# A mixture-of-experts stage with one sum instead of two, its adds released by SyncE, and the power taken for two blocks at once

### What does this kernel compute?

```python
scores = xt @ gate_w                              # xt: 4096 tokens x 256
ew, ei = jax.lax.top_k(scores, 2)
ew = jax.nn.softmax(ew, axis=-1)
wE = ...                                          # the weight of each token for each expert
h = jax.nn.gelu(jnp.einsum('td,edf->etf', xt, w1) + b1[:, None, :], approximate=False)
o = jnp.einsum('etf,efd->etd', h, w2) + b2[:, None, :]
y = _layernorm(xt[None, :, :] + o, ln_g[:, None, :], ln_b[:, None, :])
out = jnp.einsum('et,etd->td', wE, y)             # added to x
```

### Which lines change?

Every block is added into `out`. A third row of the block map holds, for block n, the count that the semaphore of the block before must have reached: that block n-1 has landed, or, where n-1 belongs to the same expert and so holds other tokens, that block n-3 has. SyncE loads this value behind each fetch, waits for it and signals `may_add`; GpSimd waits for that signal instead of for block n-2 itself. The second sum, its clearing and its joining are gone. The power is taken for two blocks in one instruction at every second step, and the normalising and the add of a block come one step later.

```diff
-                if not more:
-                    for n in range(N // P + 1):
-                        sp.dma_start(acc_dram[n * P:(n + 1) * P, :], y_dram[N:N + P, :]).then_inc(acc_clear, 16)
...
+            step(nc.vector.tensor_scalar(second[:], starts[:], float(P), None, ALU.add))
+            step(nc.vector.tensor_tensor(second[:], by_block(first), second[:], ALU.is_ge))
+            step(nc.vector.tensor_tensor(second[:], second[:], mine[:], ALU.mult))
+            step(nc.vector.tensor_reduce(same[:], second[:], AX.X, ALU.add))
+            step(nc.vector.scalar_tensor_tensor(out=same[:], in0=first[:], scalar=3.0 * P, in1=same[:], op0=ALU.is_ge, op1=ALU.mult))
+            step(nc.vector.tensor_scalar(chain_i[:], chain_i[:], -2, None, ALU.bitwise_and))
+            step(nc.vector.tensor_scalar(chain[:], chain_i[:], 8.0, None, ALU.mult))
+            step(nc.vector.scalar_tensor_tensor(out=map_f[:, 2:3], in0=same[:], scalar=-16.0, in1=chain[:], op0=ALU.mult, op1=ALU.add))
...
+    def other_experts_landed(sp, i, n):
+
+        if not isinstance(i, int) or n > 0:
+            k = slice(n, n + 1) if isinstance(i, int) else bass.ds(i * U + n, 1)
+            sp.wait_ge(added[(n - 1) % 2], sp.value_load(block_map[0:1, 2, k], min_val=16, max_val=M // 2 * 16))
+        sp.sem_inc(may_add, 1)
+
+    def wait_pair(engine, i, n):
+
+        count = i * (U // 2) + n // 2 + 1
+        if not isinstance(i, int) or count > 0:
+            engine.wait_ge(scale_ready, count)
...
                 wait_landed(sp, i, s + AHEAD - U)
                 fetch(sp, i, s + AHEAD)
+                if s >= 1 or not isinstance(i, int):
+                    other_experts_landed(sp, i, s - 1)
...
-                nc.gpsimd.tensor_tensor(scale[:, n % 4:n % 4 + 1], scale[:, n % 4:n % 4 + 1], half_neg[:, 0:1], ALU.pow).then_inc(scale_ready, 1)
+                nc.gpsimd.tensor_tensor(pair, pair, half_neg[:, 0:2], ALU.pow).then_inc(scale_ready, 1)
...
                 wait(pool, y_ready, i, n + 1)
-                wait_landed(pool, i, n - 2)
+                wait(pool, may_add, i, n + 1)
                 apart(pool)
-                nc.gpsimd.indirect_dma_start(out=sums_dram[n % 2], out_offset=bass.IndirectOffsetOnAxis(ap=table[:, n % U, 0:1], axis=0),
+                nc.gpsimd.indirect_dma_start(out=out, out_offset=bass.IndirectOffsetOnAxis(ap=table[:, n % U, 0:1], axis=0),
                                              in_=y_out[:, n % 4, :], in_offset=None, compute_op=ALU.add).then_inc(added[n % 2], 16)
...
-                if s >= 1 or later:
-                    deviation(i, s - 1)
-                if s >= 2 or later:
-                    add(i, s - 2)
+                if s % 2 == 0 and (s >= 2 or later):
+                    deviations(i, s - 1)
+                if s >= 3 or later:
+                    add(i, s - 3)
...
-            for n in range(NCH * B):
-                part = slice(n * CH, (n + 1) * CH)
-                pool.dma_start(out[part, :], acc_dram[part, :], accum_op=ALU.add, max_dma_last_dim=8192).then_inc(joined, 16)
-            pool.wait_ge(joined, NCH * B * 16)
...
-                if s >= 2 or later:
-                    normalise(i, s - 2)
+                if s >= 3 or later:
+                    normalise(i, s - 3)
```

More of the change, by code:

```diff
@@ L283, in build @@
     expert_id = place("expert_id", [P, E], F32)
-    block_map = place("block_map", [1, 2, BLOCKS + U], I32)
+    block_map = place("block_map", [1, 3, BLOCKS + U], I32)
     slot, entry = place("slot", [P, TOP, NT], U32), place("entry", [P, NT, TOP, 2], U32)
@@ L367, in build @@
     y_dram = nc.dram_tensor("moe_tokens", [N + P, C], F32).ap()
-    acc_dram = nc.dram_tensor("moe_second_sum", [N + P, C], F32).ap()
     slots_dram = nc.dram_tensor("moe_slots", [SLOTS, 2], U32).ap()
@@ L382, in build @@
     pre = [empty_ready, cleared, lo_dve, lo_pool, loaded, consts, whi, *wl.values(), mload, mdone, xh_full, xh_free]
-    acc_clear = sem("acc_clear")
     x_in, x_out, y4_out, xr_in, ctx_in = sem("x_in"), [sem(f"x_out{c}") for c in range(NCH)], sem("y4_out"), sem("xr_in"), sem("ctx_in")
@@ L407, in build @@
     expert_in, expert_high = [sem(f"expert_in{w}") for w in range(2)], sem("expert_high")
-    body = [acc_clear, x_in, *x_out, y4_out, xr_in, ctx_in, d_full, d_free, dve_step, pool_step, ln_stats, ln_rstd, ln_done, hi_done,
+    body = [x_in, *x_out, y4_out, xr_in, ctx_in, d_full, d_free, dve_step, pool_step, ln_stats, ln_rstd, ln_done, hi_done,
             qk_p1, qk_p2, qk_pieces, ones_in, v_ones, *qk_out, stack_in, quad_in, xk_p1, xk_p2, xk_pieces, xk_out, xk_in, xk_ones, v2_ones,
@@ L949, in _ @@
                 if not more:
-                    sp.wait_ge(acc_clear, (N // P + 1) * 16)
                     for w in range(2):
@@ L1545, in build, with moe @@
     batch(B - 1, False)
-    moe(nc, sem, place, overlay, moe_at, qs_at, ks_at, top, ident, half_neg, slot_base, expert_id, block_map, y_dram, acc_dram, slots_dram, w1, b1, w2, b2, ln_g, ln_b, out,
+    moe(nc, sem, place, overlay, moe_at, qs_at, ks_at, top, ident, half_neg, slot_base, expert_id, block_map, y_dram, slots_dram, w1, b1, w2, b2, ln_g, ln_b, out,
         psd, psa, psv, scatter, slots_out, expert_raw, expert_hi, expert_lo, list(wl.values()))
-def moe(nc, sem, place, overlay, moe_at, qs_at, ks_at, top, ident, half_neg, slot_base, expert_id, block_map, y_dram, acc_dram, slots_dram, w1, b1, w2, b2, ln_g, ln_b, out,
+def moe(nc, sem, place, overlay, moe_at, qs_at, ks_at, top, ident, half_neg, slot_base, expert_id, block_map, y_dram, slots_dram, w1, b1, w2, b2, ln_g, ln_b, out,
         psd, psa, psv, scatter, slots_out, expert_raw, expert_hi, expert_lo, load_sems):
@@ L1569, in moe @@
     y_out = place("y_out", [P, 4, C], F32)
-    st, mv = place("moe_st", [P, 2, 6], F32), place("moe_mv", [P, 2, 2], F32)
+    st, mv = place("moe_st", [P, 2, 6], F32), place("moe_mv", [P, 4, 2], F32)
     scale = place("moe_scale", [P, 4], F32)
     M = BLOCKS + U
-    b1_raw, b2_raw, b1_hi, b1_lo, b2_hi, b2_lo, zeros_f, cnt, cnt_i, ends, starts, at_row, first, over, mine, term, map_f, map_i = overlay(
+    b1_raw, b2_raw, b1_hi, b1_lo, b2_hi, b2_lo, zeros_f, cnt, cnt_i, ends, starts, at_row, first, over, mine, term, map_f, map_i, chain_i, chain, second, same = overlay(
         late_at, ("b1_raw", [E, FE], F32), ("b2_raw", [E, C], F32),
@@ L1578, in moe @@
         ("first", [P, 1], F32), ("over", [P, E], F32), ("mine", [P, E], F32), ("term", [P, E], F32),
-        ("map_f", [P, 2], F32), ("map_i", [P, 2], I32))
+        ("map_f", [P, 3], F32), ("map_i", [P, 3], I32),
+        ("chain_i", [P, 1], I32), ("chain", [P, 1], F32), ("second", [P, E], F32), ("same", [P, 1], F32))
     assert top[0] <= nc.sbuf_usable_end
@@ L1640, in _ @@
             sp.wait_ge(map_ready, 1)
-            for row in range(2):
+            for row in range(3):
                 sp.dma_start(block_map[0:1, row, :], map_i[0:M, row:row + 1]).then_inc(b_moved, 16)
-            sp.wait_ge(b_moved, 6 * 16)
+            sp.wait_ge(b_moved, 7 * 16)
             sp.wait_ge(tab_in0, 32)
@@ L1649, in _ @@
                            allow_small_or_imprecise_dtypes=True).then_inc(first_ready, 1)
+            nc.gpsimd.iota(chain_i[:], pattern=[[0, 1]], base=1, channel_multiplier=1).then_inc(first_ready, 1)
             scatter(range(NT))
@@ L1695, in _ @@
             step(nc.vector.tensor_scalar(at_row[:], at_row[:], float(-E * N), None, ALU.add))
-            dve.wait_ge(first_ready, 1)
+            dve.wait_ge(first_ready, 2)
             def by_block(a):
@@ L1722, in moe @@
         "sum_done", "stats_done", "var_ready", "eps_added", "scale_ready", "scaled", "gain_done", "y_ready"))
+    may_add = sem("moe_may_add")
     added = [sem(f"moe_added{n}") for n in range(2)]
-    sums_dram = (out, acc_dram)
-    joined = sem("moe_joined")
     def loop(engine, step):
@@ L1763, in _, with deviations @@
             loop(sp, step)
+            wait_landed(sp, 0, BLOCKS - 3)
+            other_experts_landed(sp, 0, BLOCKS - 1)
         @block.gpsimd
         def _(pool):
-            def deviation(i, n):
+            def deviations(i, n):
+                pair = scale[:, (n - 1) % 4:(n - 1) % 4 + 2]
                 wait_apart(pool, eps_added, i, n + 1)
-                nc.gpsimd.tensor_tensor(scale[:, n % 4:n % 4 + 1], scale[:, n % 4:n % 4 + 1], half_neg[:, 0:1], ALU.pow).then_inc(scale_ready, 1)
+                nc.gpsimd.tensor_tensor(pair, pair, half_neg[:, 0:2], ALU.pow).then_inc(scale_ready, 1)
             def add(i, n):
                 wait(pool, y_ready, i, n + 1)
-                wait_landed(pool, i, n - 2)
+                wait(pool, may_add, i, n + 1)
                 apart(pool)
-                nc.gpsimd.indirect_dma_start(out=sums_dram[n % 2], out_offset=bass.IndirectOffsetOnAxis(ap=table[:, n % U, 0:1], axis=0),
+                nc.gpsimd.indirect_dma_start(out=out, out_offset=bass.IndirectOffsetOnAxis(ap=table[:, n % U, 0:1], axis=0),
```

(12 more changed lines are left out.)

### What did one profiled run look like?

One profiled execution on the slowest core, in us unless ns is written; L12 is line 12 of the kernel. 1 busy time (PEld: TensorE's weight loads), 2 busy tenths in 40 slices (PEclk: granted clock), 3 DMA queues, 4 the chain that ended last, 5 costly groups with the idle time before them and its releaser, 6 DMA issues. The chain is left out here.

```text
span 1913.8 us, 33011 instructions
## 1 busy us (share of the span) xinstructions
PE 1578.0 (82%) x10699; PEld 1006.6 (53%) x10700; DVE 1169.8 (61%) x2882; ACT 805.3 (42%) x1600; POOL 589.2 (31%) x690
## 2 busy tenths in 40 slices
PE   4699897978998879699888797998869619999992
PEld 3243486443435854434367534444754408888881
DVE  6776465547754654588456437783445457878772
ACT  3266443333665335146643340665423433333330
POOL 4111045110112442001134410101420056787784
PEclk9699998987999989789899896999988859999996
DMA  5532115222512052253021513333224243434336
GB/s 200 93 50 63 34 27 150 65 75 40 66 45 45 17 163 59 72 65 58 24 55 31 159 40 93 45 56 101 51 63 138 78 107 49 67 62 64 61 65 115
DMA packets 113506, 139.35 MB, mean 73 GB/s; under 512 B 40212, under 2 KB 93356, under 8 KB 110788
## 3 DMA queue, kind: packets, MB, share of 16 engines
q1 hardware_dynamic: 87684, 84.67, 20.4%
q0 software_dynamic: 25680, 52.86, 12.7%
HBM read 89.97 MB, written 54.13 MB: 75 GB/s over the span
## 5 line engine op out<-in xcount | busy, mean ns | idle before, releaser
L1040 ACT ACTIVATE probs<-psa 128x512 f32<-128x512 f32 (+3 forms) x928 | 427.9, 516 | 396.3 <-PE psa L1394 237.5
L1181 DVE TENSOR_REDUCE negp<-psd 128x1 f32<-128x512 f32 (+3 forms) x768 | 384.3, 551 | 127.5 <-PE psd L1385 96.1
L1383 PE MATMUL psd<-ks,qs 96*128 96x512 bf16 (+3 forms) x768 | 267.4, 362 | 38.8 <-PEq L414 17.9
L1391 PE MATMUL psa<-qs,ks 98*128 98x512 bf16 (+3 forms) x768 | 252.1, 343 | 17.0 <-DMA qs<-mrow 11.3
L1330 PE MATMUL psv<-probs,v 128*32 128x512 f32 (+4 forms) x2048 | 237.0, 537 | 0.0
L854 POOL CAST mpiece<-negp 128x16 bf16<-128x16 f32 (+1 forms) x48 | 9.6, 200 | 615.4 <-DVE negp L1166 339.3
L1383 PEld LDWEIGHTS psd<-ks,qs 96*128 96x128 bf16 x768 | 76.9, 100 | 211.5 <-DVE negp L1181 136.1
L1186 DVE TENSOR_REDUCE negp<-psd 128x2 f32<-128x308 f32 x256 | 113.0, 474 | 84.9 <-PE psd L1495 83.0
L1391 PEld LDWEIGHTS psa<-qs,ks 98*128 98x128 bf16 x768 | 75.8, 100 | 89.8 <-ACT probs L1040 36.4
L1385 PE MATMUL psd<-hide_q,identb 128*128 128x128 bf16 x512 | 120.3, 238 | 0.0
L1493 PE MATMUL psd<-xhide_q,identb 128*128 128x308 bf16 x256 | 85.9, 340 | 33.0 <-DVE rest L546 22.1
(11 more groups left out here) (279 smaller groups left out, 3853.2 us busy)
## 6 DMA issues: line engine op xcount, KB each, us to landing
qs<-xq_pieces SPq DMA_DIRECT2D x192, 64.0 KB, 3.1
ks<-qk_pieces SPq DMA_DIRECT2D x78, 128.0 KB, 4.2
qs<-qk_pieces SPq DMA_DIRECT2D x156, 64.0 KB, 5.7
qk_pieces<-piece POOLq DMA_DIRECT2D x24, 384.0 KB, 4.1
w_raw<-w SPq DMA_DIRECT2D x16, 512.0 KB, 5.1
xq_pieces<-piece POOLq DMA_DIRECT2D x16, 384.0 KB, 3.2
moe_second_sum<-moe_tokens SPq DMA_DIRECT2D x33, 128.0 KB, 2.6
y<-x SPq DMA_DIRECT2D x4, 1024.0 KB, 5.7
```

Of the source, the lines that this page charges most:

```text
L1040: nc.scalar.activation(probs[:, n % PR, off:], psa[:, n % NA, off:], ACT.Exp, scale=D ** -0.5).then_inc(exp_done, 1)
L1181: nc.vector.tensor_reduce(negp[:, slot_, a // CH, at:at + 1], psd[:, u % ND, 0:b - a], AX.X, ALU.max, negate=True).then_inc(d_free, 1)
L1383: last = nc.tensor.matmul(bank[:, 0:bnd - a], qs[0:KS, i // TPC, h, i % TPC * P:(i % TPC + 1) * P], ks[0:KS, h, a:bnd], start=True, stop=n ...
L1391: last = nc.tensor.matmul(bank[:, off:], ks[0:KSM, h, j * P:(j + 1) * P], qs[0:KSM, c, h, off:], start=True, stop=not diag)
```

### How long did it take before?

| what | value |
|---|---|
| time, median of 3 | 1916.7 us |
| profiled execution: time, span | 1915.54 us, 1913.8 us |
| TensorE busy | 1578.0 us (82%) |
| VectorE, ScalarE, GpSimd busy | 1169.8, 805.3, 589.2 us |
| mean granted TensorE clock | 0.897 of full speed |

### What was predicted before the run?

The prediction took TensorE as the limit of the expert loop and looked behind the last block: 1916.7 - 22 for the removed join + 10 for serial adds = 1904.7 us, predicted as 1905 us, range 1898 to 1912.

### What happened to the run time?

The kernel now needs 0.81% less time.

The changed kernel takes 1903.46 us (median of 6 runs, 1898.09 to 1905.52) against 1917.14 us of the kernel before (6 runs, 1915.48 to 1926.19): a ratio of 0.9919 with a 95% interval of [0.9896, 0.9941], 13.7 us less.

The account below looks back on a forecast made before the run.

Parts of the forecast that it names:

- 22 us of joining: Behind the last add: without the eight joining transfers the end comes some 22 us earlier.
- 10 us of serial adds at the end: Behind the last matmul: adds 69, 70 and 71 run one after the other, giving back about 10 us.
- That TensorE limits it: In the expert loop: TensorE is the limit, busy 58.78 of 60 us, and the change leaves its work alone.
- the join's last landing: At the end of the kernel before: the join ends, estimated from DMA rates of the last slices, at 1909.5 us.
- two links of 5.8 us each: Behind the last matmul: each link is 1.75 us issue, 3.67 us landing and about 0.4 us signals.
- about four blocks as padding: At the end of the block list: block 71 at least is padding, and likely about four are.
- a first block of an expert delay GpSimd by 2 us: Within the loop: a first block delays GpSimd by some 2 us, and TensorE is expected not to notice.
- a way to a slower time, 1941 us: In the loop: SyncE's order makes 72 adds late, TensorE waits 36 us in all; chance of any slower time 0.07.
- What was called zero: Off the path: steps added to the block map and clearing taken away, zero; the pair's power frees a little more.

### Why the time came out near the forecast

The forecast was 1905 us, as 1916.7 us less 22 us of joining plus 10 us of serial adds at the end. 1903.46 us were measured. The kernel got faster because the join of the two sums is gone, which is worth 23.7 us; 8.6 us of that are given back at the end. The direction and this mechanism hold; several sizes were off, and they partly cancel. That the sum came within 1.5 us is partly luck, as the stretch ahead of the first block's residual sum alone differed by up to 6.7 us between the profiled executions.

**What limits the loop.** That TensorE limits it, and that GpSimd's work there is off the path, holds: between 1640 and 1700 us TensorE is busy 58.62 us after and 58.78 before. The power taken for two blocks at once, with the later order that it needs, gave no gain when put into the kernel before, but 1922.14 us, a ratio of 1.003 [1.001, 1.0049].

**The main cause: the join is gone.** The forecast took 22 us for it, from the DMA rates of the last slices. With the eight joining transfers alone left out of the kernel before, the stretch behind the last block's residual sum fell from 38.01 to 14.33 us: 23.7 us, and the time to 1896.14 us. The mechanism was right, the size 1.7 us short, because the forecast had left some 4 us between the join's last landing, by its estimate 1909.5 us, and the end of the span at 1913.8 us. In the kernel without the join the last add begins at 1889.43 us and, at the 3.67 us to landing of the last add before, lands near 1893.1, with the span ending at 1896.0: 2.9 us.

**What is given back at the end.** With one sum, padding blocks and the first block of an expert are added only when the block before has landed; one such step is called a link here. The forecast had 10 us, from two links of 5.8 us each behind the last matmul. In the changed kernel the last five adds start 4.56, 4.63, 4.50 and 5.32 us apart. The step that was mis-sized is the link: it added 1.75 us of issue to 3.67 us of landing, but the 3.67 us run from the start of GpSimd's instruction, which itself takes 1.57 us of them. A link is these 3.7 us and some 0.9 us for SyncE's wait, its signal and GpSimd's start. The last one is longer by 0.7 us, and no run shows why; most of the idle time ahead of that add stands as "issue". The forecast took about four blocks as padding; the last five adds, 67 to 71, are all linked, so the links begin ahead of the last matmul. By the ends, 22.91 - 14.33 = 8.6 us are given back. The forecast put all of it on the serial links. In the changed kernel with no wait for the block before (1896.08 us) the end was 5.65 us shorter. The later order, put into the kernel before together with the paired power, leaves one add more behind the last matmul and made the end 2.6 us longer. So about two thirds are links and one third is order.

The Trainium skill, DMA: Bandwidth & Descriptors, section Anatomy of one DMA — SWDGE (gpsimd) path, gives a GpSimd-issued DMA about 2.0 us of fixed cost, most of it the receipt of the write, plus its bytes at 436 GB/s; for 128 KB that is an estimate of 2.3 us. From the start of GpSimd's instruction the last add of the kernel before takes 3.67 us to land, 1.4 us more than that estimate; behind the instruction's 1.57 us it takes 3.67 - 1.57 = 2.1 us, which comes near it.

**Expert boundaries inside the loop.** The forecast let a first block of an expert delay GpSimd by 2 us without TensorE noticing. That TensorE does not notice holds: with no wait for the block before the loop took 293.61 us, with these waits 293.82 us, and VectorE shows no wait for the power. The 2 us were too much. Five adds of the loop, taken for first blocks, come 4.57 to 4.72 us behind the one before, where without the waits they come after 3.98 to 4.19 us: a delay of 0.4 to 0.6 us, as a link is that much longer than a block. The longest idle time of GpSimd ahead of an add between 1620 and 1875 us, 2.14 us ahead of add 36, is no such wait, since without the waits the same add has 2.16 us.

It costs little because few blocks wait. With every block made to wait, an add went every 4.7 us, VectorE waited 41.1 us for late powers, TensorE's weight loads 13.7 us for gathered tokens, and the loop grew by 36.7 us, to a time of 1945.17 us. The forecast named a way to a slower time, 1941 us, in which SyncE's order of work makes all 72 adds late and TensorE loses 36 us. SyncE does that work in the changed kernel and the loop hardly grew, so this did not come about. That the forced waits cost nearly the same is chance: there the landings made the adds late.

**What was called zero.** The extra steps of the block map, the power taken for two blocks and the clearing that falls away were put at zero, or a little better. The loop is 1.5 us longer after (293.82 against 292.30 us); the paired power and the later order alone account for 0.8 us of that, and the waits of single blocks for 0.2 us. The rest was not taken apart. The head, the stretch up to the first block's residual sum, is 1.9 us longer in the profiled executions, which says nothing: it differed by 5.8 us between two kernels with the same instructions in it. What the clearing is worth is not shown for the same reason: the three kernels with it reached that sum at 1583.49 to 1589.29 us, the three without it at 1582.63 to 1587.35 us.

By the profiled spans the sum is -23.7 for the join, +8.6 given back at the end, +1.5 in the loop and +1.9 in the head: -11.7 us, the difference of 1913.8 and 1902.1 us.

### What carries over to other kernels?

Here a second accumulator cost nothing that shows while the loop ran and its whole join, 23.7 us, at the end. A single one came out cheaper because only few of its writes must wait for another: the first block of each expert and the padding. Before summing a serial chain of transfers, look whether "issue to landing" already holds the issuing engine's own time. Compare the link of such a chain with a block of the limiting engine: with every block linked the loop went at the link's 4.7 us instead of the block's 4.1 us, and with few linked blocks the cost stood behind the last block.

### What did the hardware show that was not expected?

An indirect add of 128 rows of 1 KB that must land before the next one starts goes every 4.73 us on average over 71 adds in a row, of which 1.6 us are GpSimd's instruction. Joining 4096 x 256 f32 between two arrays in DRAM by eight accumulating transfers took 23.7 us with nothing else running. A power on 128 x 2 elements took GpSimd 820 ns on average, on 128 x 1 it took 675 ns, so two at once cost little more than one; but the loop did not get shorter by it.
